# GpSimd's second scaled copy of the expert weights: one operand and a factor per partition in place of two operands

### What is the reference?

```python
h = _L0_tok_ref(x, L0_tok_weight)
h = h + _L0_attn_ref(_layernorm(h, axis=-1), ...)
h = h + _L0_ffn_ref(_layernorm(h, axis=-1), ...)
h = h + _L1_attn_ref(_layernorm(h, axis=-1), ...)
h = h + _L1_ffn_ref(_layernorm(h, axis=-1), ...)

def _swiglu(flat, gate_w, up_w, down_w):      # inside _L1_ffn_ref
    g = flat @ gate_w.T
    up = flat @ up_w.T
    return jax.nn.silu(g) * up @ down_w.T
```

### What was edited?

The second of the two multiplications by 64 (the one in place, f32 to f32) becomes `tensor_scalar`, which reads one tensor and takes the factor from a column of 128 x 1, in place of `tensor_tensor`, which reads the tensor and the same column broadcast over 2048 elements. The first multiplication and the subtraction stay.

```diff
@@ -1576,7 +1576,7 @@
                         pool.wait_ge(w_stored[v % 2], has.per(1, 2) * 16)
                     by = factor[:, 0:1].to_broadcast([P, CUT])
                     pool.tensor_tensor(part[v % 2][:, 0, :], raw[v % 2][:, :], by, ALU.mult).then_inc(w_scaled, 1)
-                    pool.tensor_tensor(raw[v % 2][:, :], raw[v % 2][:, :], by, ALU.mult).then_inc(w_scaled, 1)
+                    pool.tensor_scalar(raw[v % 2][:, :], raw[v % 2][:, :], factor[:, 0:1], None, ALU.mult).then_inc(w_scaled, 1)
                     pool.wait_ge(w_scaled, s * 2 + 1)
                     pool.tensor_tensor(part[v % 2][:, 1, :], raw[v % 2][:, :], part[v % 2][:, 0, :],
                                        ALU.subtract).then_inc(w_split, 1)
```

### What did one profiled run look like?

One profiled execution on the slowest core, in us unless ns is written; L12 is line 12 of the kernel. 1 busy time (PEld: TensorE's weight loads), 2 busy tenths in 40 slices (PEclk: granted clock), 3 DMA queues, 4 the chain that ended last, 5 costly groups with the idle time before them and its releaser, 6 DMA issues. The chain is left out here.

```text
span 2815.4 us, 55777 instructions
## 1 busy us (share of the span) xinstructions
PE 2012.1 (71%) x16773; PEld 1498.4 (53%) x16774; DVE 1730.9 (61%) x6093; ACT 1364.9 (48%) x2560; POOL 956.0 (34%) x756
## 2 busy tenths in 40 slices
PE   0005899923876663284776777758989999999999
PEld 0002455512366663242333333447878888888888
DVE  6987777738378887774666666776423333333346
ACT  0025899933555451363666666743324434434432
POOL 4011999965058774203222222151710000000044
PEclk9998899966968776596888888978999999999999
DMA  9904877710400000059999999810246666666533
GB/s 378 413 19 162 212 209 212 219 62 5 155 1 0 0 0 4 24 184 223 302 302 304 297 301 301 250 48 4 102 149 234 232 211 239 228 216 243 219 98 113
DMA packets 249235, 483.86 MB, mean 172 GB/s; under 512 B 29105, under 2 KB 137266, under 8 KB 236082
## 3 DMA queue, kind: packets, MB, share of 16 engines
q1 hardware_dynamic: 223282, 394.54, 43.5%
q0 software_dynamic: 25856, 88.11, 10.1%
HBM read 336.26 MB, written 146.28 MB: 171 GB/s over the span
## 5 line engine op out<-in xcount | busy, mean ns | idle before, releaser
L2030 DVE SCALAR_TENSOR_TENSOR mb_full<-mb_u,mb_sg 128x512 f32<-128x512 f32 x152 | 105.0, 691 | 306.3 <-ACT mb_sg L2003 306.3
L1865 POOL DMA_INDIRECT m_y<-m_y_sorted,m_slots x64 | 64.2, 1003 | 669.4 <-issue 669.4
L869 ACT ACTIVATE a1a_prob<-a1a_neg,a1a_nmax 128x256 f32<-128x256 f32 x512 | 232.5, 505 | 4.8 <-PE a1a_tp L819 3.4
L512 PE MATMUL mb_g<-mb_xt,mb_wgu 128*128 128x256 f16 x1824 | 225.3, 274 | 8.2 <-DMA mb_wgu<-m_w_parts 5.6
L512 PE MATMUL mb_u<-mb_xt,mb_wgu 128*128 128x256 f16 x1824 | 225.2, 274 | 0.0
L802 PE MATMUL a1a_pps<-a1a_pstack,a1a_stack 64*128 64x256 f16 x512 | 112.0, 307 | 156.3 <-DVE a1a_raw L858 82.7
L869 ACT ACTIVATE a0a_prob<-a0a_neg,a0a_nmax 128x128 f32<-128x128 f32 (+1 forms) x512 | 202.2, 448 | 32.3 <-DVE a0a_nmax L928 21.2
L512 PE MATMUL mb_y<-mb_wdn,mb_act 128*128 128x256 f16 x1824 | 205.2, 273 | 0.0
L819 PE MATMUL a1a_tp<-a1a_identf,a1a_prob 128*128 128x128 f32 x1024 | 190.6, 315 | 14.4 <-ACT a1a_prob L869 13.2
L512 PEld LDWEIGHTS mb_g<-mb_xt,mb_wgu 128*128 128x128 f16 x1824 | 178.8, 98 | 29.9 <-issue 5.8
L512 PEld LDWEIGHTS mb_u<-mb_xt,mb_wgu 128*128 128x128 f16 x1824 | 179.0, 98 | 21.4
(11 more groups left out here) (383 smaller groups left out, 5168.8 us busy)
## 6 DMA issues: line engine op xcount, KB each, us to landing
mb_wgu<-m_w_parts SPq DMA_DIRECT2D x38, 2048.0 KB, 8.8
a_pos<-a1a_raw SPq DMA_DIRECT2D x256, 257.0 KB, 6.5
a1a_pos<-a_pos SPq DMA_DIRECT2D x256, 256.0 KB, 5.8
emb_ring<-in_table SPq DMA_DIRECT2D x58, 866.5 KB, 10.7
mb_wdn<-m_w_parts SPq DMA_DIRECT2D x38, 1024.0 KB, 5.7
a0a_raw<-in_m_w POOLq DMA_DIRECT2D x24, 1024.0 KB, 8.3
m_w_parts<-a0a_part POOLq DMA_DIRECT2D x24, 1024.0 KB, 5.3
m_x_sorted<-f0q_zero SPq DMA_DIRECT2D x1, 9728.0 KB, 30.5
```

What stands on the lines that cost most here:

```text
L512: last = pe.matmul(out, stationary(s, k), moving(m, k), start=j == 0, stop=j == len(pairs) - 1)
L869: last = act.activation(prob[v % 2][:, rows_of[t]], neg[v % 4][:, rows_of[t]], ACT.Exp, bias=nmax[v % 4][:, t:t + 1], scale=-1.0)
L1865: pool.indirect_dma_start(self.y[i][:, n, :], None, self.y_sorted[:, :], bass.IndirectOffsetOnAxis(ap=self.slots[:, n, i:i + 1], axis=0))\
L2030: dve.scalar_tensor_tensor(full[j % 2][:, :, :], pu[j % 2][:, :, :], 1.0 / WSCALE, sg[j % 2][:, :, :], ALU.mult, ALU.mult).then_inc(a_done, 1)
```

### What were the times without the change?

| what | value |
|---|---|
| median of 3 runs | 2813.7 us (2811.78 to 2823.4) |
| profiled execution, its time | 2817.02 us |
| profiled execution, its span | 2815.4 us |
| busy over the span | TensorE 71%, VectorE 61%, ScalarE 48%, GpSimd 34% |
| 272.5 to 583.1 us: GpSimd busy | 288.0 of 310.6 us, granted clock 0.95 |
| same stretch, others busy | TensorE 269.5, VectorE 231.0, ScalarE 271.0 us |
| 583.1 to 604.1 us: GpSimd busy | 12.5 us, the other engines 0 |

### What was expected?

GpSimd was taken to bound the first attention stage's end until the attention ends last at 583.1 us; with a 3.5 us handover the next stage opens 17.5 us earlier, so 2813.7 less 17.5 is 2796 us, range 2789 to 2805.

### What happened to the run time?

The edit cost 1.6% of the run time.

The changed kernel took 2862.4 us (median of 4 runs, 2859.14 to 2868.89) against 2815.69 us before (4 runs): the ratio is 1.0165, with a 95% interval of 1.0135 to 1.0196. It is 46.7 us slower. The profiled execution of the changed kernel has a span of 2867.3 us; it is the longest of its four runs.

What follows compares the result with a forecast made beforehand.

Steps and rivals of the forecast that it cites:

- GpSimd sets the end of the first attention stage: First attention stage: GpSimd's last store, issued at 595.26 us, bounds the end; VectorE's last operation ends at 583.1.
- the duration of the new operation: GpSimd's weight pieces: 2.2 to 2.8 us replaces 3.65 us, so 0.9 to 1.45 us leave each of 24 pieces.
- The cap on the gain: End of the first attention stage: the attention ends last, at 583.1 us, so most of GpSimd's 20 to 35 us is lost.
- The handover: Between first attention stage and next: 3.5 us from store landing to opening, the same from 583.1, opening at about 586.6.
- the 17.5 that were forecast: Opening of the next stage: 17.5 us earlier, about 586.6 in place of 604.15; what follows keeps its length.
- The way to a slower kernel: GpSimd's 24 pieces: 6.8 us idle per change of kind adds 163 us less 35, about 2925 us; slower had chance 0.03.
- the rivals: First attention stage: slowed attention or longer handover returns less, idle at kind changes costs time; 0.19 within 0.5%, 0.03 slower.

### Why was the prediction wrong?

The main cause of the outcome, 2862.4 us against 2815.7 before: the new operation on GpSimd takes 5488 ns for 128x2048 f32, where the one that it replaces took 3645, because it has only one arithmetic step. With a second step that changes nothing (plus 0.0) it took 2025 ns, with times 1.0 2026 ns, all else equal; with plus 0.0 the kernel took 2799.3 us (median of 4) against 2814.3 before. That one step makes it slow is shown, for a multiplication of f32 in this tile; why GpSimd's one-step form is slower than its two-step form stays open, since a profile gives one duration for an instruction and nothing from inside.

- That GpSimd sets the end of the first attention stage held. Its last store was issued 44.8 us later and the next stage opened 44.8 us later; 24 times the 1.843 us of longer operation is 44.2 us, which leaves 2 to 2.5 us of the 46.7 of the medians to anything else.
- The step that failed is the duration of the new operation: "Twice 1.1 to 1.4 us is 2.2 to 2.8 us for 128x2048", so that each piece would get 0.9 to 1.45 us shorter. It became 1.84 us longer, with 5.49 us in place of 3.65. The expected duration was read from an operation of the next stage with the same name, the same data type and a factor per partition, but with two arithmetic steps. The prediction named this difference and gave it no term in the sum. It is what decides: cut into halves of the very shape of that operation, 128x1024, the one-step form took 2884 ns against a median of 1381. The factor column is not the reason (with the number 64 in its place 5429 ns), and neither are other engines: the operation took 5.49 us also behind 600 us, where TensorE, VectorE and ScalarE stood still. For the two-step form the size was about right: 2.2 to 2.8 us were expected and 2.03 measured.
- The GPSIMD Engine Reference of the Trainium skill, section 4.1 (Engine selection), says that a GpSimd operation with one input is "roughly line-rate", and that one with two inputs is about twice as slow as VectorE's. The traces agree with the first for the two-step form alone: it took 0.99 ns a column, near the 1.06 of VectorE's reduction (8192 columns in 8.69 us). They do not agree for the one-step form, which took 2.68 ns, more than the 1.78 of the two-input operation that it replaced; the measurement decides. On two inputs the trace of before agrees in part: for 128x1024 f32 GpSimd's addition took 2351 ns, and VectorE's two groups of two-input operations of that shape took 1225 and 2806 ns.
- The cap on the gain, the attention's own end, was right as a mechanism and could be tested with the two-step forms. GpSimd's last store was then issued at 557 us and the next stage opened when the attention ended. The handover was mis-sized. Its 3.5 us came from the median time from a store's issue to its landing, 5.3 us; the last store of before landed in 4.4 us, 4.5 us ahead of the next stage. And it is a handover behind GpSimd's store: where the attention ended last, the next stage opened 0.33 us after VectorE. But the end of the attention is no constant: 583.1 us in the trace of before, 590.9 in the changed kernel, 596.3 with plus 0.0 and 585.9 with times 1.0. With plus 0.0 the kernel gained 15.0 us by the medians, near the 17.5 that were forecast. That it is so near is in part luck: the handover was shorter than forecast, and the attention ended 13 us later in its trace, which is of the slowest of its four runs.
- The way to a slower kernel that the prediction named, 6.8 us of idle at each change to this kind of operation, did not occur: the idle time ahead of the 24 operations is 0.0, and behind the all-reduce of the next stage it is still 6.9 us. Its sum was also off: 2813.7 plus 163 less 35 is 2942 us, not 2925. The kernel became slower by the operation's own duration, which had no place among the rivals.

### What carries over to other kernels?

Read a GpSimd duration from a row with the same number of arithmetic steps, not only with the same name, type and shape; if the profile has none, the duration of the nearest relative is only an estimate, and the range must hold the case in which the new form is the slower one. Where GpSimd multiplies by a factor in one step, it is worth trying a second step that changes nothing: here it turned 46.7 us of loss into 15 us of gain. And where side work of one engine outlasts its stage, each microsecond of it counts fully until the main work ends last, and not at all from there.

### What did the runs show of the hardware?

GpSimd runs a multiplication by a factor per partition, 128x2048 f32 in place, in 5.49 us with one step, and in 2.03 us with two (multiply and add, or multiply and multiply). The operation with more arithmetic is 2.7 times as fast. The two-operand multiplication by the broadcast column lies between, at 3.65 us.

Once GpSimd no longer ends the stage, the kernel's time moves with the end of the attention, and in these traces the attention ended the later, the lower the granted TensorE clock was. The rows are stretch 272.5 to 583 us of three traces: first the one-step operation with the number 64 as its factor, then the two-step ones, with times 1.0 and with plus 0.0. Behind start, end and length stand the busy us (and instructions) of TensorE's matmuls and weight loads, VectorE, ScalarE and GpSimd, then the granted clock as a share of full speed, the DMA share and GB/s.

```profile
272.50:583.00 310.50, 267.41 (x2432) 149.84 (x2432) 230.93 (x1342) 271.55 (x689) 289.76 (x107) 0.96 0.68 190
```

```profile
272.50:583.00 310.50, 271.79 (x2416) 151.53 (x2420) 230.32 (x1340) 270.13 (x687) 262.30 (x120) 0.94 0.76 215
```

```profile
272.50:583.00 310.50, 275.32 (x2337) 151.67 (x2337) 223.08 (x1301) 262.84 (x665) 262.50 (x122) 0.89 0.77 215
```

With a granted clock of 0.96 the attention ended at 581.7 us, with 0.94 at 585.9, with 0.89 at 596.3. The other traces fall in line: 583.1 us with 0.95 in the kernel before, 590.9 with 0.92 in the changed one, 597.4 with 0.89 in the kernel whose one-step operation is cut in halves of 1024 columns. It is not GpSimd's speed that sets this: the two kernels with 0.89, the halves and plus 0.0, have GpSimd's operation in its slow form and in its fast one. The means differ by when the clock rose. In slices of 20 us it was 0.50 to 0.56 from 270 to 290 us and 1.00 from 370 to 570 us in all six traces, that is the lower and the upper of its two levels (1.2 and 2.4 GHz). Between them it was 0.84 from 290 to 310 us and 1.00 behind that with the number 64, but 0.50 until 330 us and 0.79 from 330 to 350 us with plus 0.0. What makes it rise later in one execution than in another stays open.

The kernel's times bear it out for the forms whose stage ends with the attention. Between the profiled executions of plus 0.0 (2807.82 us, the slowest of its four runs) and of times 1.0 (2798.76 us) lie 9.1 us of device time and 10.4 us of the attention's end. The four runs of plus 0.0 are in the order of their granted clock over the whole program: 2789.73 us with 0.885, 2797.28 with 0.884, 2801.3 with 0.880, 2807.82 with 0.878. In the kernel before, whose stage ends with GpSimd, the attention could end up to 21 us later before the stage's end moved; that this makes its times steadier is likely but not shown.
